# Picking the routing gates in three parts between the slots' work, and taking the bias columns from one transposition

## The diff under test

The gates of an FFN are made in three parts: the value gates of heads 0 and 1, those of heads 2 to 7, and the output gates of all heads. The first part is made before the slots, alone. The steps of the second part are put at the ends of slots -3 to 0, those of the third at the ends of slots 1 to 4. VectorE now makes the masked product that GpSimd made. The bias columns come from one transposition of rows laid out on partitions; the products of queries and keys and the attention's setup move into slots -2 and -1; the 22 idle products go; the first two heads' value weights are split in halves.

```diff
-IDLE_PRODUCTS = 22
-PICKS = 12
-WEIGHTS_SLOT = 0
+PRODUCTS_SLOT, SETUP_SLOT = -2, -1
+PICKS, EARLY_HEADS = 13, 2
+PARTS = ((0, 0, EARLY_HEADS), (0, EARLY_HEADS, H), (1, 0, H))
+TOTALS = PICKS + 4
+PART_SLOTS = (
+    {-3: range(0, 5), -2: range(5, 9), -1: range(9, 13), 0: range(13, TOTALS + 1)},
+    {1: range(0, 5), 2: range(5, 9), 3: range(9, 13), 4: range(13, TOTALS + 1)},
+)
@@ tensor @@
-            for i, part in enumerate(parts):
-                last = mm(setup[:, 2 * P + i:2 * P + i + 1], part, ones[0:1, 0:1], start=True, stop=True)
-            last.then_inc(setup_mm, 1)
-            def keep_clock():
-                pe.wait_ge(setup_copied, 1)
-                for _ in range(IDLE_PRODUCTS):
-                    mm(rows[:], xhl[0][:, 0, 0:P], wv[:, 0, 0, 0:G, :], start=True, stop=True)
+            def attention_setup():
...
+                tr(setup[:, 2 * P:3 * P], rows_in[:].rearrange("p a r -> p (a r)"), ident[:]).then_inc(setup_mm, 1)
...
-                if t == 1 - V_AHEAD:
-                    keep_clock()
-                if t == -1:
+                if t == PRODUCTS_SLOT:
+                    products()
+                if t == SETUP_SLOT:
+                    attention_setup()
                     query(0)
@@ scalar @@
+                    act.wait_ge(early_gates, f + 1)
+                if h == EARLY_HEADS and k == 0:
                     act.wait_ge(value_gates, f + 1)
@@ vector @@
+            def odds(f, part):
+                half, n, heads = extent(f, part)
+                chain = chains[part]
+                raw = value_side[:, 0:n, half, heads]
+                chain.link(v.tensor_scalar_add(raw, raw, 1.0))
+                for t in range(n):
+                    chain.then(v.reciprocal(scores[half][:, t, heads], raw[:, t]))
...
-                    v.tensor_tensor(two, two, one, ALU.add).then_inc(done, 1)
+                    chain.then(v.tensor_tensor(p, p, two, ALU.mult))
...
+            def first_gates(f):
                 dve.wait_ge(lg_exp, f + 1)
+                odds(f, 0)
+                for s in range(7):
                     pick(f, 0, s)
+                own.settle()
+                for s in range(7, PICKS):
+                    pick(f, 0, s)
+                    if s < 11:
+                        totals(f, 0, s - 7)
+                own_totals.settle()
+                weights(f, 0, early_gates)
+            def later_gates(f, t):
+                for part in (1, 2):
+                    for s in PART_SLOTS[part - 1].get(t, ()):
+                        if s == 0:
+                            odds(f, part)
+                        if s < PICKS:
+                            pick(f, part, s)
+                        elif s < TOTALS:
+                            totals(f, part, s - PICKS)
+                        else:
+                            weights(f, part, (value_gates, output_weights)[part - 1])
@@ vector, slots of either FFN @@
-                if t == WEIGHTS_SLOT:
-                    weights(0, 1, outputs_picked, output_weights)
+                later_gates(0, t)
@@ gpsimd @@
-                g_.tensor_tensor(p, p, m, ALU.mult).then_inc(ready, 1)
```

More of the change, by code:

```diff
@@ L129, in macaron_kernel @@
         order = sb("order", [P, E], BF16)
-        rsb = sb("rsb", [P, 2 * H])
+        rsb = sb("rsb", [P, 1])
         ph = sb("ph", [P, QT])
@@ L145, in macaron_kernel @@
         first = sb("first", [P, QT * 2 * H], BF16)
+        early = sb("early", [P, 3, QT, EARLY_HEADS, E])
+        order32 = sb("order32", [P, E])
         best = sb("best", [P, QT * 2 * H, E], BF16)
@@ L198, in macaron_kernel @@
             selraw = lsb("selraw", [P, D])
[L199 to L203, removed]
+            braw = lsb("braw", [P, GH, 3, DH])
+            rows_in = lsb("rows_in", [P, P // BLK, BLK])
         oO, oN = pp[:, 0], pp[:, 1].rearrange("p (k h d) -> p k h d", k=QT, h=NH)
@@ L209, in macaron_kernel @@
         bank = [ctx.enter_context(nc.psum_tensor(f"bank{i}", [P, 512], F32)) for i in range(8)]
[L211 to L214, removed]
-                             "wv_lo_first wo_hi wo_lo").split())
[L216 to L220, removed]
+        (x_in, sel_in, heads_in, bias_in, bv_in, small_in, route_in, ones_set, ident_set, pool_own, dve_own, dve_values, dve_outputs,
+         dve_totals, tr_sel, mh_mm, mh_hi, mh_lo,
+         setup_copied, setup_mm, sel_ready, wv_hi, wv_lo, wv_lo_first, wo_hi, wo_lo) = (
+            sem(n) for n in ("x_in sel_in heads_in bias_in bv_in small_in route_in ones_set ident_set pool_own dve_own dve_values "
+                             "dve_outputs dve_totals tr_sel mh_mm "
+                             "mh_hi mh_lo setup_copied setup_mm sel_ready wv_hi wv_lo "
+                             "wv_lo_first wo_hi wo_lo").split())
+        (mv_ready, rstd_ready, xn_ready, xt_mm, xt_ready, x_hi, prep_done, lg_mm, lg_exp, early_gates,
+         value_gates, output_weights) = (
+            sem(n) for n in ("mv_ready rstd_ready xn_ready xt_mm xt_ready x_hi prep_done lg_mm lg_exp early_gates "
+                             "value_gates output_weights").split())
         (q_mm, q_hi, q_lo, s_mm, s_min, s_exp, t_mm, pt_act, pt_dve, av_mm, c_hi, c_lo, rden_ready, gn_ready,
@@ L242, in macaron_kernel @@
         wo_v = o_w.rearrange("n p d -> p n d")
-        SMALL = 4 * 16
+        SMALL = 3 * 16
         banks, holder = {}, {}
@@ L297, in _ @@
             raw_values(0)
-            sp.dma_start(braw[:], b_qkv.rearrange("(a n) -> a n", a=1)).then_inc(bias_in, 16)
+            for c in range(2):
+                sp.dma_start(braw[32 * c:32 * c + NG], b_qkv.rearrange("(g h c d) -> g h c d", g=NG, h=GH, c=3))\
+                    .then_inc(bias_in, 16)
+            sp.wait_ge(ident_set, 1)
+            sp.dma_start(rows_in[64:65].rearrange("p a r -> p (a r)").rearrange("p (h d) -> p h d", h=NH),
+                         b_qkv.rearrange("(a h c d) -> a h c d", a=1, h=NH, c=3)[:, :, 2]).then_inc(bv_in, 16)
             sp.dma_start(qraw[:], q_w.rearrange("(h p) d -> p h d", p=P)).then_inc(heads_in, 16)
@@ L462, in values @@
                         pe.wait_ge(prep_done, 2 * (j // H) + 1)
-                    if j < 2:
-                        pe.wait_ge(wv_lo_first, j + 1)
-                    elif j < H:
+                    if 2 <= j < H:
                         pe.wait_ge(wv_lo, 2 * (j - 1))
-                    else:
+                    elif j >= H:
                         pe.wait_ge(wv_in[j % 2], 16 * ((j - H) // 2 + 1))
-                o = take(what, w, WEIGHED if w >= V_AHEAD or half else (0, 1))
+                if k == 0 and j < 2:
+                    pe.wait_ge(wv_lo_first, 2 * j + half + 1)
+                o = take(what, w, WEIGHED)
                 e = slice(half * G, (half + 1) * G)
@@ L516, in _, with products @@
             prep_logits(0, (5,))
[L517 to L533, removed]
-            for i, part in enumerate(parts):
-                last = mm(setup[:, 2 * P + i:2 * P + i + 1], part, ones[0:1, 0:1], start=True, stop=True)
-            last.then_inc(setup_mm, 1)
-            def keep_clock():
-                pe.wait_ge(setup_copied, 1)
-                for _ in range(IDLE_PRODUCTS):
-                    mm(rows[:], xhl[0][:, 0, 0:P], wv[:, 0, 0, 0:G, :], start=True, stop=True)
+            def products():
+                pe.wait_ge(heads_in, 2 * 16)
+                for i in range(2):
+                    o = take("products", i, (4 + i,))
+                    for h in range(4):
+                        last = mm(o[:, h * P:(h + 1) * P], qraw[:, 4 * i + h, :], kraw[:, 4 * i + h, :], start=True, stop=True)
+                    last.then_inc(mh_mm, 1)
+            def attention_setup():
+                pe.wait_ge(small_in, SMALL)
+                rows = take("rows", 0, (7,))
+                tr(setup[:, P:2 * P], woraw[:], ident[:])
+                for t in range(3):
+                    tr(rows[:, t * P:(t + 1) * P], wraw[:, t, :], ident[:])
+                pe.wait_ge(bv_in, 16)
+                pe.wait_ge(rows_laid, 1)
+                tr(setup[:, 2 * P:3 * P], rows_in[:].rearrange("p a r -> p (a r)"), ident[:]).then_inc(setup_mm, 1)
             def constant():
@@ L743, in _, with setup_copies @@
             prep(0)
-            split_values(0, slice(0, E))
+            for e in halves:
+                split_values(0, e)
             prep_exp(0)
-            act.wait_ge(mh_mm, 1)
+            act.wait_ge(bias_in, 2 * 16)
+            for c, scale in enumerate((MHA_SCALE, 1.0)):
+                part = slice(32 * c, 32 * c + NG)
+                last = activation(rows_in[part].rearrange("p (h d) r -> p h d r", d=DH)[:, :, :, 0:3],
+                                  braw[part, :, c, :].unsqueeze(3).to_broadcast([NG, GH, DH, 3]), ACT.Copy, scale=scale)
+            last.then_inc(rows_laid, 1)
             for h in range(2):
+                act.wait_ge(mh_mm, h + 1)
```

(159 more changed lines are left out.)

42 lines of the change are left out of this document (17 added, 25 removed).

## The program it belongs to

```python
def _get_sel_gate(x, w, route_scale):              # H, E, P, K = 8, 8, 128, 2
    logits = jnp.einsum('bsd,ed->bse', x, w)
    probs = jax.nn.sigmoid(logits.reshape(B, S, H, E))
    vals, idx = jax.lax.top_k(probs, K)
    vals = vals / jnp.clip(vals.sum(-1, keepdims=True), 1e-09) * route_scale
    return (jax.nn.one_hot(idx, E) * vals[..., None]).sum(-2)

def _L0_ffn_ref(x, ...):
    gate_v, gate_o = _get_sel_gate(x, sel_v_w, rs), _get_sel_gate(x, sel_o_w, rs)
    q, k = einsum('bsd,hpd->bhsp', x, q_w), einsum('bsd,hpd->bhsp', x, k_w)
    xv = einsum('bsd,hedp->bshep', x, v_w)
    v = einsum('bshep,bshe->bhsp', xv, gate_v)
    ctx = softmax(q @ k.T * SCALE) @ v
    weighted = ctx[:, :, :, None, :] * gate_o[..., None]
    return einsum('bshep,hepd->bsd', weighted, o_w)

x = x + 0.5 * _L0_ffn_ref(_layernorm(x), ...)
x = x + attention(_layernorm(x), W_qkv, b_qkv, W_out, b_out)
x = x + 0.5 * _L0_ffn_ref(_layernorm(x), ...)
```

## Where the time went without the edit

| what | us |
|---|---|
| time before, median of 3 runs (lowest, highest) | 435.02 (434.54, 435.23) |
| span of the profiled execution, slowest core | 433.9 |
| spans of the 8 cores | 428.5 to 433.9 |
| PE busy | 367.1 (85%) |
| DVE busy | 291.0 (67%) |
| ACT busy | 280.5 (65%) |
| POOL busy | 256.0 (59%) |
| chain that ended last | PE 49%, POOL 21%, issue 11%, ACT 7%, DVE 7% |

### Profiler output for the unedited kernel

One profiled execution on the slowest core, in us unless ns is written; L12 is line 12 of the kernel. 1 busy time (PEld: TensorE's weight loads), 2 busy tenths in 40 slices (PEclk: granted clock), 3 DMA queues, 4 the chain that ended last, 5 costly groups with the idle time before them and its releaser, 6 DMA issues.

```text
span 433.9 us, 8135 instructions; the slowest of 8 cores (428.5 to 433.9 us)
## 1 busy us (share of the span) xinstructions
PE 367.1 (85%) x1679; PEld 270.1 (62%) x1679; DVE 291.0 (67%) x814; ACT 280.5 (65%) x822; POOL 256.0 (59%) x434
## 2 busy tenths in 40 slices
PE   1899999999999999974489898974468999999963
PEld 1786767877878787653346444323246778878752
DVE  3885877788787867646368677313857777778653
ACT  2315988989888879743313665761047887787852
POOL 2525568899999998984355320001046677877763
PEclk9999999999999999998556999998859999999999
DMA  5943044562807096316021021000003145423120
GB/s 139 264 135 99 1 147 118 174 208 86 270 22 244 25 316 211 131 60 230 4 60 34 2 49 26 0 2 0 1 1 119 77 196 193 171 116 119 82 100 12
DMA packets 26245, 46.07 MB, mean 106 GB/s; under 512 B 1364, under 2 KB 21206, under 8 KB 22102
## 3 DMA queue, kind: packets, MB, share of 16 engines
q1 hardware_dynamic: 26198, 45.56, 32.2%
HBM read 26.81 MB, written 16.91 MB: 101 GB/s over the span
## 4 chain that ended last, share of the span: by engine, by line
PE 49%; POOL 21%; issue 11%; ACT 7%; DVE 7%; DMA 2%; SPq 1%; POOLq 1%; ACTq 0%; DVEq 0%
PE bank L421 9%; PE bank L423 8%; PE bank L422 8%; POOL ot L1321 4%; PE bank L606 3%; POOL vt L1297 3%; PE bank L633 3%; PE bank L621 3%; PE bank L478 3%; POOL wo L1291 3%; POOL ot L1322 3%; DMA kraw<-in_L_ffn_k_w 2%; POOL vv L1303 2%; POOL xs L1323 2%; ACT vt L782 2%
## 5 line engine op out<-in xcount | busy, mean ns | idle before, releaser
L1112 DVE SCALAR_TENSOR_TENSOR vt<-bank,gate,vt 128x128 f32<-128x128 f32 x256 | 72.0, 344 | 44.4 <-ACT vt L782 44.4
L782 ACT ACTIVATE vt<-bank,gate 128x128 f32<-128x128 f32 x256 | 73.4, 381 | 34.3 <-PE bank L423 16.7
L1297 POOL TENSOR_TENSOR vt<-vt 128x256 f32<-128x256 f32 x64 | 47.2, 738 | 38.4 <-DVE vt L1112 38.2
L816 ACT ACTIVATE ot<-bank,gn 128x128 f32<-128x128 f32 x192 | 55.1, 378 | 15.0 <-PE bank L423 11.9
L421 PE MATMUL bank<-wv,xhl 128*128 128x512 f32 x128 | 53.1, 415 | 11.6 <-ACT vt L782 10.5
L1126 DVE SCALAR_TENSOR_TENSOR ot<-bank,gn,ot 128x128 f32<-128x128 f32 x192 | 53.6, 342 | 13.8 <-ACT ot L816 13.8
L423 PE MATMUL bank<-wv,xhl 128*128 128x512 f32 x128 | 52.0, 406 | 0.0
L422 PE MATMUL bank<-wv,xhl 128*128 128x512 f32 x128 | 51.9, 405 | 0.0
L1176 DVE TENSOR_REDUCE mmax<-bank 128x1 f32<-128x512 f32 x64 | 40.5, 685 | 16.5 <-PE bank L606 11.7
L1138 DVE TENSOR_TENSOR pt<-bank,pt 128x512 fp32r<-128x512 f32 x48 | 32.9, 685 | 18.0 <-ACT pt L804 18.0
L891 ACT ACTIVATE pm<-bank 128x512 f32<-128x512 f32 x64 | 34.9, 600 | 15.3 <-PE bank L621 15.0
(11 more groups left out here) (184 smaller groups left out, 827.1 us busy)
## 6 DMA issues: line engine op xcount, KB each, us to landing
wv_split<-wv SPq DMA_DIRECT2D x8, 1024.0 KB, 5.8
wo_split<-wo SPq DMA_DIRECT2D x8, 1024.0 KB, 8.6
wv<-wv_split SPq DMA_DIRECT2D x8, 1024.0 KB, 6.8
wo<-wo_split SPq DMA_DIRECT2D x8, 1024.0 KB, 4.8
rawv<-in_L_ffn_v_w SPq DMA_DIRECT2D x8, 512.0 KB, 7.2
rawo<-in_L_ffn_o_w SPq DMA_DIRECT2D x8, 512.0 KB, 9.4
alone<-qk SPq DMA_DIRECT2D x28, 64.0 KB, 2.0
qraw<-in_L_ffn_q_w SPq DMA_DIRECT2D x1, 512.0 KB, 7.9
```

Source lines behind the costliest of these rows:

```text
L782: last = activation(vt[:, w % 2, e * P:(e + 1) * P], o[:, e * P:(e + 1) * P], ACT.Copy, scale=gate[:, f, k, h * E + e:h * E + e + 1])
L816: last = activation(ot[:, u % 3, e * D:(e + 1) * D], o[:, e * D:(e + 1) * D], ACT.Copy, scale=gn[:, j % 2, k, e:e + 1])
L1112: last = v.scalar_tensor_tensor(o, p[:, e * P:(e + 1) * P], gate[:, f, k, h * E + G + e:h * E + G + e + 1], o, ALU.mult, ALU.add)
L1297: own.link(g_.tensor_tensor(a[:, 0:2 * P], a[:, 0:2 * P], a[:, 2 * P:4 * P], ALU.add))
```

## A guess before measuring

VectorE was to bound the kernel through slot 4, ending it 4 to 5 us late in each FFN; with about two thirds absorbed later, 1.5 us lost per FFN, 3 us in all, gave 438.0 us, range 431.0 to 443.0.

## Timing with the edit

The kernel now needs 3.9% more time.

The change took 452.20 us (451.54 to 452.83, 4 runs) against 434.83 us for the kernel before: 17.4 us slower, ratio 1.0394 (95% interval 1.0374 to 1.0414). The profiled execution has a span of 450.0 us. In a few executions of some kernels the cores of one half of the chip showed a lower granted clock and took longer; the ratios leave these out, the medians do not, which moves them by at most 0.2 us.

The account below looks back on a forecast made before the run.

Parts of the forecast that it names:

- The direction: Whole kernel: a loss of 1.5 us in each FFN, 3 us in all; chance of slower 0.64, of faster 0.28.
- the mechanism up to slot 4: Early slots of each FFN: VectorE, given some 19 and 17 us of steps inside eight slots, becomes the bound through slot 4.
- The first gates: Before the slots: about 5.8 us in place of 12.1, so the second FFN's first weighing starts 6.2 us earlier.
- The head start of the first FFN: Setup of the first FFN: without serial bias columns and the wait for them it starts about 8 us earlier.
- The length of the steps: Gate steps inside the slots: part two 9 us, part three 7.7 us in the second FFN and 10.3 in the first.
- The gaps: Between dependent VectorE steps, as parts no longer run interleaved: about 0.11 us each time.
- The end of slot 4: VectorE ends slot 4 of each FFN 4 to 5 us later than before.
- later slots absorb about two thirds: Slots after slot 4, where VectorE has slack: they absorb about two thirds of the delay, leaving 1.5 us in each FFN.

## Looking back

### Why the prediction came out wrong

**The main cause.** The change moves the picking of the gates of heads 2 to 7 and of all output gates into the first eight slots of each FFN, ahead of row maxima that TensorE's next work depends on. VectorE is the bound there (9.3 and 9.4 us busy of 10 in the windows from 40 to 60 us, against 7.5 and 8.4 before) and TensorE, the bound before, waits. With those steps left out the kernel took 423.8 us instead of 452.2; with only the output gates' steps left out it took 434.9. The steps cost 28.4 us. The rest of the change gains 11.0 (434.8 to 423.8), about half of it in each FFN: the first takes 194.3 us for 199.7 and the second 129.1 for 134.9, whose first weighing starts 6.5 us earlier. So 17.4 us of loss are left.

**The direction held, and the mechanism up to slot 4.** The prediction had VectorE become the bound through slot 4, and a loss. It put the loss at 3 us in all, with 443 us as the upper end; it was 17.4.

**The first gates: right in the second FFN.** It gave them 5.8 us in place of 12.1 and 6.2 us of head start. They run from 314.45 to 320.0 us, 5.5 us, and the first weighing comes 6.5 us earlier after the normalisation.

**The head start of the first FFN: mis-sized.** Foretold were about 8 us; in the slowest cores the first weighing on ScalarE starts at 23.71 us for 27.95, 4.2 us earlier, and over all cores it moved from between 26.4 and 28.0 us to between 23.5 and 25.7. The first gate step was made to wait for the load of the route scale, until 16.2 to 19.4 us by core; with that load issued behind x's the step started at 12.4 to 12.7 and the kernel took 447.3 us. This wait is visible in the diff, which makes the step wait for a transfer far down the queue.

**The length of the steps: somewhat short.** Part two was put at 9 us and part three at 7.7 in the second FFN and 10.3 in the first. Summed over the slots from the first step's start to the start of the work behind the last, they took 10.0, 8.9 and 12.0 us. The gaps were sized rightly: with the steps spread over seven slots for each part, running those of the two parts in turn instead of in sequence took the kernel from 448.1 to 441.5 us. What the estimate left out is that steps with both sides in SBUF now run beside GpSimd's folds, and some of them take longer there; how much of the extra length this makes was not measured apart:

```profile
37.93 0.17 DVE L1056 TENSOR_TENSOR gsum<-tops 128x24 f32<-128x24 f32 x1
38.15 0.73 POOL L1328 TENSOR_TENSOR vt<-vt 128x256 f32<-128x256 f32 x1 [1.99 <-DVE vt L1155]
38.21 0.71 DVE L1058 TENSOR_SCALAR gsum<-gsum 128x24 f32<-128x24 f32 x1
39.02 0.30 DVE L1060 RECIPROCAL gsum<-gsum 128x24 f32<-128x24 f32 x1
```

In this timeline of the change a step over 24 numbers takes 0.71 us; it starts 0.06 us behind GpSimd's fold and ends with it. The same operation over 64 numbers took 0.20 us before the slots. The Trainium skill, "SBUF — State Buffer", section "SBUF: two separate sides", says that VectorE, in a 2-port mode or with two inputs in SBUF against a GpSimd operation that reads SBUF, shares a pair of ports with GpSimd as an exclusive lock, held for a whole instruction by whichever starts first. The trace fits that rule if this step ran in such a mode, which the trace does not show.

**The end of slot 4: mis-sized.** "4 to 5 us later in each FFN" was 7.3 us in the first (VectorE's last step of the slot ends at 62.6 us, before at 55.4) and 6.9 us in the second (44.0 us after the normalisation for 37.1). In the second the longer steps, 2.2 us, make the difference. In the first the steps were 2.7 us longer and the head start about 4 us smaller, which together is more than was missing, so the estimate came out nearer than its terms; where the rest went was not traced.

**The step that failed: "later slots absorb about two thirds".** In place of two thirds, the later slots absorbed nothing. In the second FFN a delay of 6.6 us at tile 2 is 6.8 us at the end of the span; in the slowest cores' first FFN, 7.3 us at slot 4 became 9.5. The cleanest case is core 3, where the granted clock was 1.00 from 60 to 180 us before and after the change: TensorE's transposes of the probabilities of tile 5 start 10.0 us later after the normalisation than before, those of tile 16 10.1, those of tile 31, the last, 10.0. Only behind the last tile do 2.5 us come back. VectorE does have slack in later slots, but the slack of an engine that is not the bound gives nothing back. Windows of the change's second FFN: window, us, PE, PEld, DVE, ACT, POOL, PEclk, DMA share, GB/s.

```profile
350.00:360.00 10.00, 9.95 (x46) 7.99 (x46) 7.10 (x23) 7.36 (x25) 4.85 (x10) 0.86 0.05 20
360.00:370.00 10.00, 10.00 (x54) 8.20 (x52) 7.37 (x23) 7.79 (x27) 8.08 (x17) 1.00 0.38 140
370.00:380.00 10.00, 9.96 (x52) 7.76 (x51) 7.08 (x24) 8.24 (x30) 7.71 (x16) 1.00 0.29 107
```

TensorE is busy for 9.95 to 10.00 of 10 us in each and its work is fixed, so each microsecond that it had stood still stays lost. The term turned the prediction's own 8 to 10 us of delay into 3; without it the forecast would have been 443 to 445 us, and with the delays as measured at slot 4, 14.2 us, 449. Of the 3 us that are left the lower clock of the slowest core is the likely source; no run separates them.

**The clock was left out, and cost the slowest core about 5 us.** Windows of two cores of the change in the same execution: first core 1, the slowest (450.0 us), then core 3 (445.6 us). The columns are the same; the granted clock stands behind the five busy times.

```profile
60.00:70.00 10.00, 7.85 (x25) 6.11 (x26) 6.52 (x19) 4.65 (x14) 4.37 (x7) 0.66 0.34 92
90.00:100.00 10.00, 10.00 (x43) 8.36 (x43) 7.64 (x22) 8.24 (x26) 8.83 (x14) 0.81 0.11 42
110.00:120.00 10.00, 10.00 (x43) 8.32 (x42) 8.09 (x22) 8.06 (x26) 8.88 (x14) 0.81 0.07 27
```

```profile
60.00:70.00 10.00, 7.71 (x37) 6.13 (x38) 8.42 (x22) 6.59 (x19) 5.71 (x9) 1.00 0.35 93
90.00:100.00 10.00, 9.61 (x46) 7.53 (x45) 7.97 (x23) 8.88 (x30) 8.84 (x16) 1.00 0.40 120
110.00:120.00 10.00, 10.00 (x51) 7.89 (x49) 8.25 (x25) 9.00 (x31) 9.14 (x16) 1.00 0.41 121
```

The two cores start their first weighing at 23.7 and 23.5 us, and VectorE ends slot 4 at 62.6 and 62.8. Between 63 and 69 us the products of 512 columns follow each other every 0.43 us in core 1, where they take 0.23 at the upper level, and core 1 needs 8.2 us from tile 4 to tile 5 where core 3 needs 5.9. From tile 8 to tile 16 it needs 42.0 us for 39.3. It ends the first FFN after 209.2 us for 204.3. So the clock has 4.9 us in the slowest core. Up to 70 us it is low behind TensorE's waits, which are the main cause's; why it is low again from 90 to 120 us, with TensorE busy throughout, is open. Less of it shows in the kernel's time, since the next core ends only 1.4 us earlier (448.6 us). With idle products placed in some of the waits the kernel took 450.6 us for 452.2, with overlapping intervals; its slowest core again had a granted clock of 0.74 from 60 to 70 us.

### What to carry to other kernels

Work moved off a serial prologue must be counted against the engine that takes it, slot by slot, and against what waits behind it in that engine's program: here 11 us of gain cost 28. When the engine that sets the pace has no idle time later (here TensorE, 9.95 to 10.00 of 10 us), put the delay at the end of the disturbed stretch into the sum whole; another engine's slack does not repay it. And two dependent chains run in turn fill each other's gaps; splitting them up gives the gaps back, and a wait added at the head of a chain belongs at the step that uses the value.

### What the runs showed of the hardware

A dependent step on VectorE costs about 0.1 us more than its own duration: over 128 numbers 0.33 to 0.39 us from start to start, and 0.20 to 0.21 us where another chain's step stands between. Over some 34 steps an FFN this was 6.6 us of kernel time. Short steps are dear in themselves: 0.22 us over 64 numbers and 0.35 over 192, so three times the numbers cost 1.6 times as much. The Trainium skill, "VectorE: DVE Perf Modes", section "The TRN2 errata", says that VectorE pays a fixed cost per instruction, so that many small tiles pay it each time. By that rule, the trace agrees.

In the change's slowest core the granted clock averaged 0.89 from 80 to 100 us and 0.87 from 100 to 120 with TensorE busy throughout, where the slowest core of the kernel before had 1.00. Core 3 of the same execution had 1.00 as well and went from tile 8 to tile 16 in 39.3 us, where the slowest core took 42.0. So the clock can stay lower on one core, with TensorE busy all the time, while another core that does the same work has it whole. Why it fell there is open.
